# Rebuilding the preparation of a vision tower's first stage: x fetched at once, parameters fetched as they lie and turned by TensorE, tables made between the first steps

## The chip, the cores and the metric

The kernel runs on one core of a Trainium2 chip, in one launch. The metric is the device time of an execution in microseconds; lower is better. Everything is float32, and matrix products on TensorE are either float32 or float32 split into two parts (type `fp32r`).

## The reference, cut to what matters

64 images of 3x112x112 go through a tower: a convolutional tokenizer, then an attention block and a soft mixture of experts, each followed by a layer norm. The change is in the tokenizer alone, in how its parameters reach the chip:

```python
x = gelu(bn(conv(x, w0, 1, 1), s0, b0))                        # 3 -> 12 channels, 3x3
# 49 regions of 16x16, each with its own weights (49*12 channels in all):
y = gelu(bn(conv(xr, wdw, 1, 1, groups=49*12), sdw, bdw))      # depthwise 3x3
y = bn(conv(y, wpw, 1, 0, groups=49), spw, bpw)                # pointwise 12 -> 12
x = gelu(y + xr)
x = gelu(bn(conv(x, w1, 4, 0), s1, b1))                        # 12 -> 48, 4x4 stride 4
x = gelu(bn(conv(x, w2, 2, 0), s2, b2))                        # 48 -> 48, 2x2 stride 2
x = bn(conv(x, w3, 2, 0), s3, b3)                              # 48 -> 192, 2x2 stride 2
# -> 49 tokens of 192 per image, then
h = layernorm(h + attention(h)); h = layernorm(h + soft_moe(h))
```

## The kernel before, in words

`tower` calls three phases in turn: `conv_phase`, `attention_phase`, `ffn_phase`. Only `conv_phase` is touched. Five engines run their own programs in it and meet by semaphores: SP issues DMAs, ACT (ScalarE), POOL (GpSimd), DVE (VectorE) and PE (TensorE).

The work is 49 steps, one per region, seven regions to a row of the picture. In step r, PE runs `first_conv(r)` (L637: 18 matmuls, L639: 9 matmuls, 512 columns each) into one set of PSUM banks, `depthwise(r-1)` (L661) and `pointwise(r-3)` (L678), and every seven steps `strided_conv` (L702) and two smaller convolutions. ACT applies the Gelus, DVE splits x into two parts (`split`, L512 and L514), builds the depthwise matrices (L531 to L539) from the table TAB and the pointwise matrices (L552 to L562) from the table TQ, and adds (L572). SP moves the output of each step between partitions (GQ<-G, DQ<-D) and fetches the next row of x during the first six steps of a row.

Before step 0 comes the preparation, all of which is over before the first step starts. ACT's queue issues 24 small DMAs (`param`, L261), several of which gather single elements: the depthwise weights, wpw and spw, as [12 channels x regions]. POOL clears X (L354) and after that builds the identity matrix, the selector matrices SEL and a mask, and zeroes buffers; XT is zeroed whole (L390). SP issues x only after L354 (`sp.wait_ge(x_cleared, 1)`). DVE waits for `CST_MASKS` on POOL, builds masks (L412 to L434), waits for all 24 parameter DMAs, scales the parameters and waits for each own instruction before the next:

```python
            dve.wait_ge(cst, CST_MASKS)
            ...
            dve.wait_ge(par, 16 * NPAR)
```

PE waits for `SCALED`, then spreads parameters over partitions by multiplying with SEL: w0 and b0 (L594, L596), the depthwise table (L599), the pointwise table (L601, L613), and, after DVE has copied these, transposes w1, w2, w3 (L605 to L608) and spreads w1 (L620). DVE copies every result out of PSUM, and PE and ACT both wait for the last of these copies (`PREP_DONE`). What is built: W0 and W0B (first convolution), TAB and TBD (depthwise), TQ and TQB (pointwise), W1, W2, W3 (strided convolutions).

Of the kernel before, what the change touches and what calls it, by code (L numbers as in the profile page):

```python
# [72 lines left out]
def conv_phase(nc, a, XT, Y1, ident):  # L73

    x = a["x"]
    with ExitStack() as ctx:
# [42 lines left out]
        SEL = space[0:C2, 4480:5632].rearrange("p (s n) -> p s n", n=P)  # L119
# [7 lines left out]
        s12 = raw[0:CH, 2471:2471 + REGIONS + 588]  # L127
# [16 lines left out]
        w2p = early[0:C2, 1152:1664].rearrange("o (y x c) -> o y x c", x=2, y=2)  # L144
        w3p = early[0:96, 1664:2176].rearrange("o (h x c) -> o h x c", h=2, x=2)

        CST_MASKS, CST_DONE = 21, 27
        SCALED = 46
        COPIED = SCALED + 1 + 15 + 2 + 2 + 4 + 7
        TRANSPOSED = COPIED + 6  # L150
        PREP_DONE = TRANSPOSED + 3
        HALVES = ((0, NP // 2), (NP // 2, NP))

        BANKS = bank_sets()

        x_cleared = sem("x_cleared")
        x_loaded = sem("x_loaded")
        x_hi = sem("x_hi")
        x_split = sem("x_split")
        par = sem("par")  # L160
# [3 lines left out]
        tr = sem("tr")  # L164
# [20 lines left out]
        NPAR = 24  # L185
# [16 lines left out]
        def _(sp):  # L202
            def image_rows(gy, h, c):
# [36 lines left out]
            for step in range(REGIONS + 1):  # L240
# [4 lines left out]
                if gy < GRID - 1 and g < 6:  # L245
                    if g == 0:
                        sp.wait_ge(x_split, GRID * gy + 1)
                        sp.wait_ge(x_cleared, 2)
                    image_rows(gy + 1, g // CIN, g % CIN)
# [9 lines left out]
        def _(act):  # L259
            def param(dst, src):  # L260
                act.dma_start(dst, src, allow_slow_non_contiguous=True).then_inc(par, 16)  # L261

            param(w0s[:, :, :], a["w0"].rearrange("o c a b -> c o (a b)"))
            param(s0s[:, :], a["s0"].rearrange("(a o) -> a o", a=1).broadcast_to([CIN, CH]))
            param(T12[:, O_DW:O_BDW].rearrange("c (r t) -> c r t", t=9), a["wdw"].rearrange("(r c) u a b -> c r (u a b)", c=CH))
            param(s12[:, 0:REGIONS], a["sdw"].rearrange("(r c) -> c r", c=CH))
            param(T12[:, O_BDW:O_PW], a["bdw"].rearrange("(r c) -> c r", c=CH))
            param(T12[:, O_BPW:TW], a["bpw"].rearrange("(r c) -> c r", c=CH))
            param(T12[:, O_PW:O_BPW], a["wpw"].rearrange("q c u v -> c (q u v)"))
            param(s12[:, REGIONS:], a["spw"].rearrange("(a q) -> a q", a=1).broadcast_to([CH, 588]))  # L270
            param(b0s[:, :], a["b0"].rearrange("(c u) -> c u", u=1))
            param(w1s[:, :], a["w1"].rearrange("o c a b -> o (c a b)"))
            param(w2s[:, :], a["w2"].rearrange("o c a b -> o (c a b)"))
            param(w3s[:, :, :], a["w3"].rearrange("(h o) c a b -> o h (c a b)", h=2))
            param(s123[0:C2, 0:1], a["s1"].rearrange("(c u) -> c u", u=1))
            param(s123[0:C2, 1:2], a["s2"].rearrange("(c u) -> c u", u=1))
            param(s123[:, 2:4], a["s3"].rearrange("(h o) -> o h", h=2))
            param(b3v[:, :], a["b3"].rearrange("(h o) -> o h", h=2))
            for b, name in ((b1v, "b1"), (b2v, "b2")):
# [1528 lines left out]
```

## Time and profile before

| | us |
|---|---|
| median of 3 runs (lowest, highest) | 2438.48 (2432.73, 2440.76) |
| the profiled execution, its own time | 2440.75 |
| its span in the trace | 2439.0 |

| busy over the span | PE | PEld | DVE | ACT | POOL |
|---|---|---|---|---|---|
| us | 2310.7 | 1582.4 | 1274.8 | 1165.8 | 174.1 |
| share | 95% | 65% | 52% | 48% | 7% |

PE is the busiest engine over the whole span. Busy shares are averages over stages with different limits; the first slices of the page (61 us each) show PE at 2 and 8 tenths where every later slice has 8 or 9. PEld is TensorE's loading of weights, which lies beside its matmuls. DMA engines are busy in the first third (the tokenizer) and nearly idle after it.

### The profile page before, as it was taken

To read this page: it belongs to the slowest core of one execution; us is meant where nothing else is said; L and a number is where in the kernel's file an instruction comes from. 1 tells how busy PE (TensorE), PEld (TensorE's weight loads), DVE (VectorE), ACT (ScalarE), POOL (GpSimd) and SP (SyncE) were. 2 spreads that over 40 slices of the span, in tenths; PEclk is the share of its full clock that TensorE was granted. 3 is DMA by queue.
4 is the path that set the end of the run, shared out by engine and by line. 5 is a ranking of instruction groups with operands and counts; after the bars stand their busy time and mean duration, and the time that the engine had idled before them with its cause. 6 is when DMAs were issued, how large, how long until landed. Compare 5 with 4: busy or idle time off the path is not lost.

```text
span 2439.0 us, 53933 instructions
## 1 busy us (share of the span) xinstructions
PE 2310.7 (95%) x20515; PEld 1582.4 (65%) x20515; DVE 1274.8 (52%) x3166; ACT 1165.8 (48%) x1703; POOL 174.1 (7%) x283
## 2 busy tenths in 40 slices
PE   2889999999998987999999999999999999999998
PEld 1445555555554775777777777777777777777776
DVE  5333433434333564555555555555555555555554
ACT  0354655555554653444544544544454454454443
POOL 4000000000000250000000000000000000000000
PEclk9999999999999998999999999999999999999999
DMA  5799998999875400000000000000000000000000
GB/s 29 92 146 126 131 125 132 128 127 132 118 119 77 115 1 1 2 4 1 1 1 2 1 1 2 1 1 2 1 1 1 2 1 1 2 1 1 2 1 3
DMA packets 67613, 99.97 MB, mean 41 GB/s; under 512 B 45873, under 2 KB 53586, under 8 KB 67487
## 3 DMA queue, kind: packets, MB, share of 16 engines
q1 hardware_dynamic: 56664, 97.87, 27.1%
q10 hardware_dynamic: 10825, 0.31, 0.8%
q8 instruction: 94, 1.54, 0.4%
q14 instruction: 30, 0.25, 0.1%
HBM read 18.58 MB, written 2.41 MB: 9 GB/s over the span
## 4 chain that ended last, share of the span: by engine, by line
PE 52%; ACT 6%; issue 2%; DVE 1%; ACTq 0%; POOL 0%; POOLq 0%; DVEq 0%
PE psf L1586 13%; PE psf L1576 12%; PE psf L1619 10%; PE psf L1600 8%; PE psf L1611 4%; PE psf L1592 3%; ACT L1663 2%; ACT L1658 2%; ACT C L1655 1%; PE psf L1616 1%; PE psf L1625 1%; ACT HF L1663 1%; PE psf L1628 1%; DVE ZT L1741 1%; ACT LT L1658 0%
## 5 line engine op out<-in xcount | busy, mean ns | idle before, releaser
L1663 ACT ACTIVATE HF<-psf 128x768 f32<-128x768 f32 x512 | 387.1, 808 | 258.5 <-PE psf L1576 258.1
L1586 PE MATMUL psf<-HF,CT 128*64 128x384 f32 x2048 | 386.8, 499 | 0.3 <-DVE YT L1711 0.3
L1576 PE MATMUL psf<-R,FD 64*128 64x384 f32 x3072 | 338.6, 352 | 7.5 <-ACT HF L1663 7.5
L1619 PEld LDWEIGHTS psf<-FW,YT 128*128 128x128 f32 (+1 forms) x1280 | 212.5, 189 | 135.1 <-issue 133.1
L1619 PE MATMUL psf<-FW,YT 128*128 128x384 f32 (+1 forms) x1280 | 294.9, 360 | 1.8 <-DVE LT L1727 1.8
L572 DVE SCALAR_TENSOR_TENSOR GQ<-ps,TQB,GQ 128x512 f32<-128x512 f32 x147 | 101.6, 745 | 370.6 <-PE ps L678 370.6
L1600 PE MATMUL psf<-FW,ZT 128*128 128x192 f32 x1536 | 291.9, 325 | 0.7 <-DVE ZT L1741 0.7
L1576 PEld LDWEIGHTS psf<-R,FD 64*128 64x128 f32 x3072 | 256.2, 185 | 52.8 <-issue 37.2
L1649 ACT ACTIVATE R<-psf 128x384 fp32r<-128x384 f32 x256 | 125.9, 492 | 297.2 <-PE psf L1619 297.2
L1738 DVE COPY ZS<-psf 128x384 f32<-128x384 f32 x256 | 142.6, 557 | 237.7 <-PE psf L1586 236.4
L1702 DVE TENSOR_TENSOR R<-psf,R 128x384 fp32r<-128x384 f32 x256 | 142.7, 558 | 237.4 <-ACT R L1649 234.7
L1600 PEld LDWEIGHTS psf<-FW,ZT 128*128 128x128 f32 x1536 | 260.5, 189 | 2.7 <-issue 1.8
L1586 PEld LDWEIGHTS psf<-HF,CT 128*64 128x64 f32 x2048 | 124.3, 136 | 156.2 <-issue 155.9
L309 ACT ACTIVATE GQ<-GQ 128x512 f32<-128x512 f32 x147 | 157.8, 1136 | 45.4 <-DVE GQ L572 45.3
L1741 DVE COPY ZT<-psf 128x384 f32<-128x384 f32 x256 | 142.5, 557 | 56.7 <-PE psf L1592 38.0
L678 PE MATMUL ps<-DQ,WP 32*32 32x512 f32 x2744 | 156.8, 593 | 6.0 <-issue 5.1
L661 PE MATMUL ps<-G,WD 32*32 32x480 f32 (+1 forms) x3528 | 152.6, 577 | 2.4 <-issue 2.4
L291 ACT ACTIVATE G<-ps,b0v 128x512 f32<-128x512 f32 x147 | 90.4, 685 | 118.4 <-PE ps L639 118.4
L637 PE MATMUL ps<-XS,W 54*128 54x512 f32 x882 | 134.0, 448 | 13.6 <-issue 7.9
L637 PEld LDWEIGHTS ps<-XS,W 54*128 54x128 f32 x882 | 86.3, 198 | 76.5 <-issue 53.5
L639 PE MATMUL ps<-XS,W0B 118*128 118x512 f32 x441 | 130.9, 444 | 0.0
L1651 ACT ACTIVATE FD<-psf 128x256 fp32r<-128x256 f32 x128 | 49.3, 385 | 165.7 <-PE psf L1628 165.7
(244 smaller groups left out, 2712.7 us busy)
## 6 DMA issues: line engine op xcount, KB each, us to landing
GQ<-G SPq DMA_DIRECT2D x196, 192.0 KB, 5.2
DQ<-D SPq DMA_DIRECT2D x100, 192.0 KB, 7.2
DQ<-Y SPq DMA_DIRECT2D x96, 192.0 KB, 7.5
X<-in_x SPq DMA_DIRECT2D x42, 224.0 KB, 8.4
out_tokens<-fo SPq DMA_DIRECT2D x64, 36.8 KB
FW<-in_fw SPq DMA_DIRECT2D x1, 2304.0 KB, 11.2
RAW<-in_fw SPq DMA_DIRECT2D x4, 384.0 KB, 4.9
RAW<-in_fw SPq DMA_DIRECT2D x8, 192.0 KB, 3.5
```

Source lines behind the costliest of these rows:

```text
L309: act.activation(dst, src, ACT.Gelu).then_inc(g3, 1)
L637: mm(ps[:, base + h, :], W0[rows, pw, kx, :], XS[rows, r % 2, px, :, kx:kx + RS], start=(n == 0), stop=(n == 8))
L661: ins = mm(out, WD[of, r % 2, t, kx, :], v, start=(kx == 1), stop=(kx == 2))
L678: ins = mm(ps[of:of + 32, base + to, :], WP[m, r % 2, w, :], DQ[m, r % 2, NREG * src:NREG * src + NREG], start=start, stop=stop)
L1576: ins = mm(ps[:, HB + 2 * c + img, 0:HH], D[IMG[img], e % 2, pd, P * c:P * c + P], R[IMG[img], e % 2, pr, cols], start=(n == 0), stop=(n = ...
L1586: ins = mm(ps[IMG[img], ZB, 0:HH], CT[:, i // 2 % 2, c, IMG[img]], HF[:, 2 * (i % 2) + c, img, :], start=(c == 0), stop=(c == 1))
L1600: ins = mm(ps[:, OB, 0:E], ZT[:, i % 2, x, :], W2[:, 3 * i + x, :], start=(i + x == 0), stop=(i == STAGES - 1 and x == 2))
L1619: ins = mm(b[:, 0:HH], YT[0:rows, s, py, :], W1[0:rows, pw, HH * i:HH * i + HH], start=(n == 0), stop=(n == 4))
L1663: act.activation(HF[:, 2 * (i % 2) + c, :, :], ps[:, HB + 2 * c:HB + 2 * c + 2, 0:HH], ACT.Gelu_apprx_tanh).then_inc(h_act, 1)
L1702: dve.tensor_tensor(R[:, e % 2, 1, cols], b[:, 0:HH], R[:, e % 2, 0, cols].bitcast(F32), ALU.subtract).then_inc(m_cp, 1)
L1738: dve.tensor_copy(ZS[:, i % 2, :], ps[:, ZB, 0:HH]).then_inc(z_cp, 1)
L1741: dve.tensor_copy(ZT[:, i % 2, :, :], b[:, 0:3 * P].rearrange("p (x n) -> p x n", n=P)).then_inc(m_cp, 1)
```

## The change

All in `conv_phase`. The start:

- DVE instead of POOL clears X, and only its edge columns and the 32 partitions that hold no complete input (two memsets). The rows above the picture come by DMA from a zero row. SP issues x after the first of these memsets, as 18 DMAs instead of 12. The second slot of X and XT are zeroed by POOL once the first depthwise matrices are made, and of XT only what no token fills.
- Parameters of the regions are fetched in 6 DMAs with the region as partition (`NAT`, 49 x 300), scaled there by DVE, turned by 23 transposes on PE into T12, copied by ACT. The parameters of w1 to w3 and the later biases (15 DMAs) go to SP's queue behind x.
- ACT zeroes W0B, W1, WP, W2, W3 and a part of GQ, and takes the copies out of PSUM from DVE. T12, TAB and TBD are made before step 0.
- TAB and TQ now have the region as inner index, so DVE reads them with a step of 49 elements.
- W0's masks are multiplied in for three taps at once (5 instructions of 576 instead of 15 of 192), and many waits of DVE for itself go.

Moved between the first steps: DVE's masks behind the second `split`; the pointwise table in three parts, in steps 0 and 1; the turning of w1 to w3 in step 3; the spreading of w1 in step 4.

```diff
@@ SP
+                else:
+                    sp.dma_start(dst[p:p + 1], zrow[0:1, :].unsqueeze(1).broadcast_to([1, HALF, SIDE])).then_inc(x_loaded, 16)
...
             sp.wait_ge(x_cleared, 1)
-            for h in range(2):
+            for h in (1, 0):
                 for c in range(CIN):
+                    if h == 0 and c == 1:
+                        sp.wait_ge(x_cleared, 2)
                     image_rows(0, h, c)
...
@@ ACT
-            param(T12[:, O_DW:O_BDW].rearrange("c (r t) -> c r t", t=9), a["wdw"].rearrange("(r c) u a b -> c r (u a b)", c=CH))
-            param(T12[:, O_PW:O_BPW], a["wpw"].rearrange("q c u v -> c (q u v)"))
...
+            param(NAT[:, N_DW:N_SDW], a["wdw"].rearrange("(r c) u a b -> r (c u a b)", c=CH), par_nat)
+            param(NAT[:, N_PW:N_SPW], a["wpw"].rearrange("(r o) c u v -> r (o c u v)", o=CH), par_nat)
+            for at, name in ((N_SDW, "sdw"), (N_BDW, "bdw"), (N_SPW, "spw"), (N_BPW, "bpw")):
+                param(NAT[:, at:at + CH], a[name].rearrange("(r c) -> r c", c=CH), par_nat)
...
+            act.wait_ge(nat_mm, 1)
+            for bank, lo, hi in ((3, 0, 490), (4, 490, 980), (5, 980, TW)):
+                act.activation(T12[:, lo:hi], ps[0:CH, bank, 0:hi - lo], ACT.Copy).then_inc(t12_cp, 1)
+            act.wait_ge(tab_mm, 1)
+            for t in range(3):
+                act.activation(TAB[:, t, :], ps[:, t // 2, 0:O_BDW], ACT.Copy)
+            for t, bank, lo in ((0, 0, O_BDW), (2, 1, O_BDW), (1, 2, 0)):
+                ins = act.activation(TBD[:, t, :], ps[:, bank, lo:lo + REGIONS], ACT.Copy)
+            ins.then_inc(tab_cp, 1)
...
@@ POOL
-            pool.memset(X[:, 0, :, :], 0.0).then_inc(x_cleared, 1)
...
-            step(pool.memset(XT[:, :, :, :], 0.0))
+            pool.wait_ge(wd_ok, 1)
+            pool.memset(X[32:64, 1, :, 1:1 + SIDE], 0.0).then_inc(x_second, 1)
+            pool.wait_ge(x_second, 1)
+            step(pool.memset(XT[0:96, :, :, :].rearrange("p o b (i n) -> p (o b i) n", i=2)[:, :, TOKENS:SLOT], 0.0))
...
@@ DVE
+            dve.memset(X[:, :, :, 0:XW:XW - 1], 0.0).then_inc(x_cleared, 1)
+            dve.memset(X[32:64, 0, :, 1:1 + SIDE], 0.0).then_inc(x_cleared, 1)
+            dve.wait_ge(cst, CST_IDENT)
...
+            dve.wait_ge(par_nat, 16 * 6)
+            v = NAT[:, N_DW:N_SDW].rearrange("r (c t) -> r c t", t=9)
+            step(dve.tensor_tensor(v, v, NAT[:, N_SDW:N_BDW].unsqueeze(2).broadcast_to([REGIONS, CH, 9]), ALU.mult), False)
...
+                if r == 0:
+                    dve.wait_ge(tab_cp, 1)
                 for dy in range(3):
-                    at = 9 * r + 3 * dy
-                    ins = dve.tensor_tensor(MD[:, dy], TAB[:, :, at:at + 3].unsqueeze(3).broadcast_to([P, 3, 3, RS]),
+                    at = 3 * dy * REGIONS + r
+                    ins = dve.tensor_tensor(MD[:, dy], TAB[:, :, at:at + 2 * REGIONS + 1:REGIONS].unsqueeze(3).broadcast_to([P, 3, 3, RS]),
...
@@ PE
+            pe.wait_ge(prep, NAT_OK)
+            natural = ident[0:REGIONS, 0:REGIONS]
+            for t in range(9):
+                nc.tensor.transpose(ps[0:CH, 3, REGIONS * t:REGIONS * t + REGIONS], NAT[:, N_DW + t:N_DW + t + 9 * (CH - 1) + 1:9], natural)
...
+            def pointwise_table(k):
+                if k == 0:
+                    pe.wait_ge(prep, W0_OK)
+                    pe.wait_ge(cst, CST_MASKS)
+                wait(pe, tq_cp, k)
+                for j, (lo, hi) in enumerate(HALVES):
+                    ins = mm(ps[:, 6 + j, 0:hi - lo], SEL[0:CH, 6 + k, :], T12[:, O_PW + lo:O_PW + hi], start=True, stop=True)
...
             for step in range(LAST_STEP + 1):
                 if step < REGIONS:
                     first_conv(step)
+                if step < 2:
+                    pointwise_table(step)
+                if step == 3:
+                    small_weights()
+                if step == 4:
+                    strided_weights()
...
                 if 1 <= step <= REGIONS:
                     depthwise(step - 1)
+                if step == 1:
+                    pointwise_table(2)
```

PE's program, from the end of the preparation to the first depthwise step, before (L620 spreads w1; L637 and L639 are the first convolution; L661 is depthwise):

```order
L613 MATMUL ps<-Y 128x294 x2
L615 MATMUL ps<-Y 128x49 x2
L620 MATMUL ps<-Y 128x192 [waits prep]
L620 MATMUL ps<-Y 128x192 x2
L637 MATMUL ps<-XS,W 128x512 [waits x_split,prep]
L637 MATMUL ps<-XS,W 128x512 x17
L639 MATMUL ps<-XS,W0B 128x512 x9
L637 MATMUL ps<-XS,W 128x512 [waits c0_act,x_split]
L637 MATMUL ps<-XS,W 128x512 x17
L639 MATMUL ps<-XS,W0B 128x512 x9
L661 MATMUL ps<-G,WD 32x512 [waits c0_act,wd_ok]
```

And in the change (L665 and L668 spread the depthwise table; L716 and L718 are the first convolution, L677 is a part of the pointwise table, L740 depthwise):

```order
L665 MATMUL ps<-Y,GQ 128x490
L668 MATMUL ps<-Y,GQ 32x49 x4
L716 MATMUL ps<-XS,W 128x512 [waits x_split,tab_cp,prep]
L716 MATMUL ps<-XS,W 128x512 x17
L718 MATMUL ps<-XS,W0B 128x512 x9
L677 MATMUL ps<-Y,GQ 128x294 [waits cst,prep]
L677 MATMUL ps<-Y,GQ 128x294
L716 MATMUL ps<-XS,W 128x512 [waits c0_act,x_split]
L716 MATMUL ps<-XS,W 128x512 x17
L718 MATMUL ps<-XS,W0B 128x512 x9
L677 MATMUL ps<-Y,GQ 128x294 [waits tq_cp]
L677 MATMUL ps<-Y,GQ 128x294
```

The pointwise table has moved from ahead of the first convolution to behind it, and the first convolution now waits for the copied depthwise table (`tab_cp`).

ACT's program around its first Gelu, before (L261 issues parameter DMAs, L291 is the first Gelu):

```order
L261 DMA b2v<-in_b 48x1
L261 DMA b2v<-in_b 16x1
L291 ACT_TABLE_LOAD [waits c0_mm]
L291 ACTIVATE G<-ps,b0v 128x32x16 [waits prep]
L291 ACTIVATE G<-ps,b0v 128x32x16 x2
```

And in the change (L316 copies T12, L319 and L321 TAB and TBD, L348 is the first Gelu, L326 copies TQ):

```order
L316 ACTIVATE Y<-ps 12x490 [waits nat_mm]
L316 ACTIVATE Y<-ps 12x490
L316 ACTIVATE Y<-ps 12x147
L319 ACTIVATE TAB<-ps 128x441 [waits tab_mm]
L319 ACTIVATE TAB<-ps 128x441 x2
L321 ACTIVATE TBD<-ps 128x49 x3
L348 ACT_TABLE_LOAD
L348 ACTIVATE G<-ps,b0v 128x32x16 [waits c0_mm]
L348 ACTIVATE G<-ps,b0v 128x32x16 x2
L326 ACTIVATE TQ<-ps 128x588 [waits tq_mm]
```

The load of the Gelu table stood behind the wait for the first convolution and now stands ahead of it.

## Rows read from the trace of the kernel before

**Rows 1.** Stretches: from:to, length, busy us (instructions), granted clock, DMA share, GB/s.

```profile
0.00:66.90 66.90, 17.21 (x52) 11.03 (x53) 40.05 (x92) 0.00 (x0) 26.02 (x33) 1.00 0.50 27
66.90:850.00 783.10, 743.12 (x10164) 432.85 (x10164) 320.22 (x1047) 414.68 (x569) 16.77 (x19) 0.97 0.83 122
```

**Rows 2.** Timeline of the preparation: start, length, engine, line, tile, count, idle before.

```profile
0.94 3.13 POOL L354 MEMSET X<- 118x3648 f32 x1
...
4.10 0.39 SPq L208 DMA_DIRECT2D X<-in_x  x1
...
4.56 21.82 ACTq L261 DMA_DIRECT2D Y<-in_spw  x1
...
6.32 5.20 POOL L350 TENSOR_SCALAR_AFFINE_SELECT Y<-Y 12x128 f32<-12x128 f32 x11
...
14.20 0.72 DVE L412 TENSOR_REDUCE mY<-ident 128x16 f32<-128x128 f32 x2 [14.20 <-POOL W L384]
...
15.60 6.93 POOL L390 MEMSET XT<- 97x8192 f32 x1
...
16.00 0.82 DVE L417 TENSOR_TENSOR mX<-mX,ident 118x18 f32<-118x18 f32 x4
...
17.04 9.31 DVE L421 COPY mYL<-mY 128x16 f32<-128x16 f32 x3
...
33.14 0.55 DVE L427 COPY GQ<-mX 64x128 f32<-64x128 f32 x2
...
39.42 0.72 PE L594 MATMUL ps<-w0c,Y 3*118 3x108 f32 x2 [39.42 <-DVE GQ L451]
...
39.94 0.88 PE L596 MATMUL ps<-b0s,Y 12*128 12x1 f32 x4
...
40.69 1.98 PE L599 MATMUL ps<-Y 12*128 12x490 f32 x2
...
42.46 2.16 PE L601 MATMUL ps<-Y 12*128 12x294 f32 x4
...
48.06 0.55 DVE L472 CAST W<-GQ 118x384 fp32r<-118x384 f32 x1
...
53.95 0.52 PE L605 MATMUL ps<-ident,Y 48*48 48x48 f32 x4 [5.73 <-DVE TQ L485]
...
59.16 0.92 PE L615 MATMUL ps<-Y 12*128 12x49 f32 x4
...
62.27 2.29 PE L620 MATMUL ps<-Y 48*128 48x192 f32 x6 [2.19 <-DVE TQB L495]
```

**Rows 3.** DMA queues from 0 to 40 us: packets, MB, share of 16 engines.

```profile
q10 hardware_dynamic: 10825, 0.31, 46.2%
q1 hardware_dynamic: 3456, 1.46, 37.5%
```

**Rows 4.** Timeline of the first steps, from the first convolution on.

```profile
66.02 0.76 DVE L514 TENSOR_TENSOR XS<-X,XS 118x576 fp32r<-118x576 f32 x1
...
66.92 4.21 PE L637 MATMUL ps<-XS,W 54*128 54x512 f32 x18 [2.36 <-DVE XS L514]
...
74.52 1.28 ACT L291 ACT_TABLE_LOAD   x1 [74.52 <-PE ps L639]
...
75.81 1.85 ACT L291 ACTIVATE G<-ps,b0v 128x512 f32<-128x512 f32 x3
...
77.80 4.21 PE L637 MATMUL ps<-XS,W 54*128 54x512 f32 x18 [3.37 <-ACT G L291]
...
88.03 2.59 PE L637 MATMUL ps<-XS,W 54*128 54x512 f32 x18
```

**Rows 5.** Stretches in the first steps, columns as in rows 1.

```profile
78.00:82.00 4.00, 4.00 (x19) 2.88 (x19) 0.00 (x0) 0.00 (x0) 0.00 (x0) 0.50 0.87 149
112.00:141.00 29.00, 19.22 (x277) 9.96 (x283) 6.90 (x25) 11.48 (x16) 0.00 (x0) 0.88 1.07 145
```

**Rows 6.** Lines of DVE from 66.9 to 850 us: busy us, mean ns, idle before.

```profile
L531 DVE TENSOR_TENSOR MD<-TAB,mYL 128x144 f32<-128x144 f32 x147 | 36.2, 301 | 3.7 <-PE ps L661 3.7
```

More of the change, by code:

```diff
@@ L286, in first_gelu, with strided_weights @@
+            def strided_weights():
+                act.wait_ge(w1_mm, 1)
+                for x in range(3):
+                    v = ps[:, 6 + (x + 1) // 2, 256 * (x // 2):256 * (x // 2) + 4 * C2].rearrange("p (k o) -> p k o", k=4)
+                    act.activation(W1[:, x, :, 0:C2], v, ACT.Copy).then_inc(w1_cp, 1)
             def first_gelu(r):
@@ L468, in _ @@
-            zeros = zero_row[0:KS, 0:1].unsqueeze(1).broadcast_to([KS, 3, P])
-            for part in range(2):
-                step(dve.tensor_copy(W0B[:, part, :, :], zeros))
+            for dy in range(3):
+                m = mXF[:, dy].unsqueeze(1).broadcast_to([KS, 3, CH, RS])
+                w = w0r[:, dy].unsqueeze(3).broadcast_to([KS, 3, CH, RS])
+                if dy == 0:
+                    step(dve.tensor_tensor(X0, w, m, ALU.mult))
+                else:
+                    step(dve.tensor_tensor(X1, w, m, ALU.mult))
+                    step(dve.tensor_tensor(X0, X0, X1, ALU.add))
@@ L476, in _ @@
                 step(dve.tensor_copy(hi, v))
-                step(dve.tensor_tensor(W0B[r, 1, :, 64 * h:64 * h + 64], v, hi.bitcast(F32), ALU.subtract))
-            dve.wait_ge(tr, 2)
-            for t in range(3):
-                step(dve.tensor_copy(TAB[:, t, :], ps[:, t // 2, 0:O_BDW]), False)
-            for t in (0, 2):
-                step(dve.tensor_copy(TBD[:, t, :], ps[:, t // 2, O_BDW:O_PW]), False)
-            for k in range(2):
-                step(dve.tensor_copy(TQ[:, k, :].rearrange("p (s n) -> p s n", s=2), ps[:, 2 + 2 * k:4 + 2 * k, 0:NP // 2]), False)
@@ L547, in pointwise_matrices @@
                 wait(dve, pw_mm, 3 * (r - 1))
-                natural, turned, both = (TQ[:, k, CH * r:CH * r + CH] for k in range(3))
+                if r == 0:
+                    dve.wait_ge(tq_cp, 3)
+                natural, turned, both = (TQ[:, k, r:r + REGIONS * (CH - 1) + 1:REGIONS] for k in range(3))
                 def block(i, rows_, lo, n_):
@@ L575, in _ @@
             split(0)
-            for step in range(LAST_STEP + 1):
-                if step + 1 < REGIONS:
-                    split(step + 1)
-                if step < REGIONS:
-                    depthwise_matrices(step)
-                if 2 <= step <= REGIONS + 1:
-                    pointwise_matrices(step - 2)
-                if step >= 3:
-                    add(step - 3)
-                if step >= 12 and step % GRID == 5:
-                    tokens(step // GRID - 1)
+            split(1)
+            masks()
+            for at in range(LAST_STEP + 1):
+                if 1 <= at < REGIONS - 1:
+                    split(at + 1)
+                if at < REGIONS:
+                    depthwise_matrices(at)
+                if at == 1:
+                    small_scaled()
+                if 2 <= at <= REGIONS + 1:
+                    pointwise_matrices(at - 2)
+                if at >= 3:
+                    add(at - 3)
+                if at >= 12 and at % GRID == 5:
+                    tokens(at // GRID - 1)
             tokens(GRID - 1)
@@ L625, in first_conv, with strided_weights @@
+            def strided_weights():
+                pe.wait_ge(w_cp, 1)
+                for x in range(3):
+                    lo = 256 * (x // 2)
+                    ins = mm(ps[:, 6 + (x + 1) // 2, lo:lo + 4 * C2], SEL[:, 3 + x, :], w1t[:, :, :].rearrange("p k o -> p (k o)"),
+                             start=True, stop=True)
+                ins.then_inc(w1_mm, 1)
             def first_conv(r):
                 base = BANKS["c0", r]
+                if r == 0:
+                    pe.wait_ge(prep, W0_OK)
+                    pe.wait_ge(tab_cp, 1)
```

293 lines of the change are left out of this document (156 added, 137 removed).

## The prediction, made before the result was known

> **What bounds the kernel now.** I read the stretches first. The kernel has a preparation of 66.9 us and then 783 us of convolution steps, in which PE is busy for 743 us [rows 1]; the rest is not touched. In the preparation PE is busy for 17.2 of 66.9 us and DVE for 40.1 [rows 1]: no engine is full, the stretch is a chain of waits. The steps are bound by PE. So whatever brings the first matmul of the steps (66.92) [rows 4] forward moves everything behind it by as much, and whatever PE gets to do in the steps is to be subtracted.
>
> The timeline then shows what the chain is made of [rows 2]. POOL clears X until 4.07, and x is issued only at 4.10. DVE starts at 14.20, released by POOL. From 17.04 on, three copies of 16 elements take 9.31 us while POOL's 6.93 us memset of XT runs. The small parameter gathers hold ACT's queue for 21.82 us in one issue. PE starts at 39.42. By the DMA queues, the parameters are 10825 packets for 0.31 MB and take 46.2% of 16 engines over 40 us, which is 18.5 us of all engines; x is 3456 packets and 37.5%, which is 15.0 us [rows 3]. Parameters cost more DMA time than x, and x lands late because of them.
>
> The 9.31 us are a case for the Trainium skill, page "SBUF — State Buffer", section "Who interferes with whom": DVE copies in their two-port mode and any GpSimd operation take one pair of ports in turn, and the second blocks for the whole instruction. The trace agrees. By that rule POOL's late memsets could hold up DVE again in the first steps; that is priced below from rows.
>
> **When the first matmul can start after the change.** Three chains meet there. I work them out from durations of the same or the nearest operation.
>
> DVE and PE, tables. DVE starts at about 0.8 (POOL's first instruction is at 0.94). Edge memset 0.3; memset of 3584 elements, which no row shows on DVE: at best like the cast of 384 elements without its fixed part, say 2 us, at worst 4, I take 3.4, near POOL's 3.13 for 3648 [rows 2]. That is 4.5. Five additions for mX at 0.2 = 1.0 (four took 0.82). Fifteen copies for the mask: the pair of the large kind took 0.55, so 0.23 a piece = 3.4, plus 1.0 for meeting POOL's short operations (0.47 each by 5.20 for 11). 9.9. w0c 0.3, the scaling of NAT 0.6: 10.8. PE meanwhile does w0 and b0 in 1.4 (39.42 to 40.82) and then 23 transposes. Four of 48x48 took 0.52, so 0.13 each, 3.0; if they ran at the pace of the 12x490 products' weight loads, 0.3 each, 7. I take 3.0: PE at 14.8. ACT copies 490, 490 and 147 columns: by 1.85 for three of 512 [rows 4] 1.6 in all, 16.4. PE spreads the depthwise table, 2 x 1.98 and 0.4 = 4.4, 20.8. ACT copies three of 441 and three of 49: 1.7 + 0.6, 23.1. Four handovers at 0.1: **23.5**. Bounds 20.5 (memset 2, no meeting with POOL) and 28.5.
>
> DVE, W0. From w0's product (11.5), five operations on 576 elements at 0.79 (0.76 [rows 4] and a gap), then W0 and W0B 2.5, then the first split 1.2: 19.2. Not last.
>
> x. Its packets need 15.0 us of all engines [rows 3]. Issued from 1.2 on, flowing a microsecond later, beside 0.3 thousand packets of parameters instead of 10.8 thousand: 17.5. The other end is what the trace shows with the crowd in place, the last issue at about 16 and 12 us to land: 28. I take 17.5, since the crowd is gone, so 18.7 with the split. Not last. Late parameters (15 DMAs on SP, some 7 us of issuing) stand between x and the first residual move; that move is due only after the first Gelu, past 32, so they are hidden; uncovered they would cost these 7 us.
>
> So the start moves from 66.92 to 23.5: **-43.4** (-46.4 to -38.4).
>
> **What changes in the steps.**
>
> Gap after the first convolution. Before, PE stood still for 3.37 us: the Gelu table load of 1.28 and the Gelu of 1.85 lie between [rows 4]. Now the load is ahead of the wait, under the convolution, and PE does the first part of the pointwise table (2.16 [rows 2]) in the gap of 2.1 that remains. The second convolution starts at 2.3 behind the first instead of 3.37: **-1.0** (-1.3 to 0).
>
> Clock. The second convolution ran its 18 matmuls in 4.21, at granted clock 0.50 (1.2 GHz) [rows 5], and the third in 2.59 [rows 4]; the gap of 3.37 stood ahead of it. With the gap filled I expect the second at the fast level of 2.4 GHz, about 5.1 instead of 7.2 with its second half: **-2.2** (0 to -2.2).
>
> Pointwise table, parts 2 and 3, with the biases: 2.16 + 2.16 + 0.92 = 5.2 on PE at the pace of the preparation [rows 2]. If the fast clock holds, about half of that. Both are in PE's way, since behind each stands work that is ready: **+3.5** (2.7 to 5.2). ACT copies are in time: part 2 is copied while PE does the first depthwise step.
>
> w1 to w3. 0.52 for four transposes, and eight more in about 2.6, then 2.29 for L620: 5.4; at the fast level some 3. **+4.0** (3.0 to 5.4).
>
> Given back. From 112 to 141, PE is idle 9.8 of 29 us, with the DMA share at 1.07 and the clock down to 0.88 on average [rows 5]. DMA sets the pace there, and work of PE ahead of it lets the DMAs catch up. What was late is partly so still, since the DMAs also start sooner relative to the steps. **-2** (-5 to +4).
>
> Costed at nothing: DVE's masks (about 4.5 us) lie under the first convolution of 7.5 us, and the depthwise matrices follow at about 27.5, needed at 23.5 + 7.5 + 2.3 + 5.1 = 38.4, when the second convolution ends. If that cover were gone, it would be those 4.5. POOL's late memsets (3.1, 1.6 and 3.5 us by 6.93 for 8192 elements) run from 27.5 to 36; the cast of the third split may be held until then, so the split is over at 37.2; its convolution is due behind the second one, two parts of the table and a depthwise step, past 42. Five microseconds of cover.
>
> **Sum.** -43.4 - 1.0 - 2.2 + 3.5 + 4.0 - 2 = -41.1. From the profiled execution's own 2440.75 that is 2399.6. That execution stood 2.3 above the median of the runs shown (2438.48), so I predict 2397.5.
>
> **Rivals.**
>
> Late x (or parameters). x lands at 26 to 28, as before, and the start is at 28 to 29: 5.5 us later, 2403. For it: 18 issues at about 0.55 each take 10 us, and DMAs of x took 12 to land. Against: 18.5 us of parameter packets are gone.
>
> No clock, nothing given back. PE's moved work is all at the slow pace and in the way, and the second convolution too: 5.2 + 5.4 = 10.6 for the tables and w1 to w3 instead of 7.5, so +3.1, +2.2 for the clock, +2 for the stall: 2405. For it: the tables use 12 of 128 rows and the fast level was never shown with them. If the stall also grows by 4, 2409.
>
> More given back. The 9.8 us of idle time take 5 of PE's new work, and the start is at 21: 2392.
>
> Strided tables, the other sign. DVE now reads TAB and TQ with a step of 49 elements in every step of 49. L531 costs 36.2 us in all [rows 6]; the pointwise matrices cost about as much. If both doubled and all of it were in the way, that is +72: 2470. It decides from 42/49 = 0.86 us per step in PE's way. Against: DVE is busy 320 of 783 us [rows 1], so a step has 9 us to spare, and each table element is repeated 16 or 4 times before the next is read. The Trainium skill speaks against the change here: "SBUF — State Buffer", section "Door 1: The DMA port swizzle", notes that accesses beyond a line of 16 bytes pay a penalty, so a step of more than 4 float32 is not free. No row here shows it; by that rule L531 would lengthen by some share of its 301 ns, and with the cover the sum would stay.
>
> The change not doing what it says: the first matmul still near 60, because a wait of the preparation is left on the path (2432 to 2438). The order of instructions shows nothing of the kind.
>
> **How the numbers follow.** My forecast (2391 to 2402) 0.60; late x 0.14; no clock, nothing given back 0.14; more given back 0.08; not doing what it says 0.02; strided tables or another loss 0.02. The range 2388 to 2410 takes in all but the last two and the tails. A measurement of this kernel tells 0.3%, 7.3 us, from no change; only the last two cases reach above 2431: faster 0.97, same 0.015, slower 0.015.
>
> **What would show it.** The first matmul of the first convolution at 20 to 28 us, released by ACT's table copies; x landed before 20; no ACT table load between the first two convolutions; the second convolution's 18 matmuls in 2.6 us; L531's successor near 301 ns. A start later than 30, or steps 0 to 6 longer by more than 9 us, would make it wrong.

## The result and the profile after

| | before | changed |
|---|---|---|
| median of 4 runs, us (lowest, highest) | 2435.61 (2428.04, 2440.76) | 2398.59 (2394.91, 2401.38) |
| the profiled execution, its own time | 2440.75 | 2399.79 |
| its span in the trace | 2439.0 | 2397.8 |
| PE busy | 2310.7 | 2311.5 |

The ratio is 0.9843 with a 95% interval of [0.9817, 0.9869]: 37 us faster by the medians, 41 us by the two profiled executions. PE has as much work as before; it starts it earlier.

Stretches of the changed kernel, columns as in [rows 1]. The first three cut the span at the start of the first convolution of step 0 (22.58) and of step 48 (696.24); the others are used below.

```profile
0.00:22.50 22.50, 7.40 (x41) 4.49 (x41) 15.55 (x41) 9.18 (x17) 6.28 (x23) 1.00 1.01 82
22.50:696.20 673.70, 650.66 (x9058) 376.53 (x9058) 279.55 (x935) 353.58 (x487) 8.50 (x3) 0.96 0.89 126
696.20:2397.80 1701.60, 1653.46 (x11440) 1205.09 (x11439) 962.61 (x2167) 813.71 (x1225) 147.79 (x250) 0.99 0.03 8
66.10:105.20 39.10, 36.84 (x472) 21.76 (x471) 16.02 (x52) 21.56 (x30) 0.00 (x0) 0.91 1.07 163
33.00:51.00 18.00, 18.00 (x148) 11.38 (x157) 9.74 (x32) 5.23 (x10) 4.15 (x2) 0.84 0.98 134
46.00:48.00 2.00, 2.00 (x9) 1.16 (x6) 0.03 (x1) 0.00 (x0) 0.00 (x0) 0.50 1.06 102
```

The same cuts of the kernel before, behind its preparation, and its steps 4 to 6:

```profile
66.90:737.40 670.50, 640.29 (x9026) 366.50 (x9026) 271.73 (x909) 351.64 (x478) 0.00 (x0) 0.97 0.89 126
737.40:2439.00 1701.60, 1653.17 (x11440) 1204.86 (x11439) 963.05 (x2167) 814.19 (x1225) 148.06 (x250) 0.99 0.04 8
107.10:152.70 45.60, 35.82 (x469) 19.22 (x465) 15.16 (x47) 20.75 (x27) 0.00 (x0) 0.93 1.08 151
```

The preparation fell from 66.9 us [rows 1] to 22.5, the 48 steps grew by 3.2 although PE does 10.4 us more in them, and the last 1701.6 us did not move at all. So the gain was made in the first 23 us, and the question inside the steps is only who paid for the added work.

Timeline of the changed kernel (columns as in [rows 2]), preparation and first steps:

```profile
0.96 0.20 POOL L421 MEMSET ident<- 128x128 f32 x1
1.26 0.39 SPq L224 DMA_DIRECT2D X<-in_x  x1
2.03 3.04 DVE L470 MEMSET X<- 32x3584 f32 x1 [0.80 <-issue]
...
11.24 0.26 DVE L489 TENSOR_TENSOR Y<-Y 49x108 f32<-49x108 f32 x1 [1.50 <-DMA Y<-in_bpw]
...
15.11 3.63 PE L665 MATMUL ps<-Y,GQ 12*128 12x490 f32 x4 [1.29 <-ACT Y L316]
...
19.13 1.40 ACT L319 ACTIVATE TAB<-ps 128x441 f32<-128x441 f32 x3 [4.07 <-PE ps L668]
20.40 0.44 ACT L321 ACTIVATE TBD<-ps 128x49 f32<-128x49 f32 x3
20.86 1.28 ACT L348 ACT_TABLE_LOAD   x1
21.18 0.46 DVE L557 CAST XS<-X 118x576 fp32r<-118x576 f32 x1 [2.96 <-DMA X<-in_x]
21.68 0.76 DVE L559 TENSOR_TENSOR XS<-X,XS 118x576 fp32r<-118x576 f32 x1
22.58 4.21 PE L716 MATMUL ps<-XS,W 54*128 54x512 f32 x18 [3.52 <-DVE XS L559]
...
29.98 1.25 PE L677 MATMUL ps<-Y,GQ 12*128 12x294 f32 x4
...
38.44 1.25 PE L677 MATMUL ps<-Y,GQ 12*128 12x294 f32 x4
...
44.22 3.31 PE L716 MATMUL ps<-XS,W 54*128 54x512 f32 x18
47.45 3.21 PE L718 MATMUL ps<-XS,W0B 118*128 118x512 f32 x9
...
155.16 3.85 PE L782 MATMUL ps<-GQ,W 32*64 32x384 f32 x74
163.62 5.20 PE L782 MATMUL ps<-GQ,W 32*64 32x384 f32 x54 [4.62 <-issue]
```

Read beside [rows 2, 4]: x is issued at 1.26 instead of 4.10. Nothing of DVE waits for POOL's long memsets. ACT copies the depthwise table until 20.84. The Gelu table load, at 74.52 and behind a wait before, is at 20.86 and under one. But the last wait of the start is not for the tables: DVE waited 2.96 us for x, the split came after it, and PE started when it was done.

The DMA queues of the changed kernel from 0 to 24 us, columns as in [rows 3], show what x had to pass:

```profile
q1 hardware_dynamic: 5008, 1.77, 90.2%
q10 hardware_dynamic: 405, 0.06, 4.1%
```

The 10825 small packets [rows 3] are gone, and 405 are left. Yet the engines are nearly full over the stretch (90.2% and 4.1%), since x now starts at once and the later parameters share SP's queue (q1).

The strided table read, the rival of the other sign, over the same stretch of the steps (columns as in [rows 6]):

```profile
L578 DVE TENSOR_TENSOR MD<-TAB,mYL 128x144 f32<-128x144 f32 x147 | 36.2, 301 | 4.8 <-PE ps L740 4.8
```

301 ns before and 301 ns after. The note in the Trainium skill ("SBUF — State Buffer", section "Door 1: The DMA port swizzle") that reads beyond a line of 16 bytes pay a penalty did not show here, with a step of 49 float32. This is a mild test of it: each element of the table is read 16 times in a row before the next, and what a step costs when every read takes it is not shown.

### The profile page after: what moved, and what is told of

It is laid out like the page before. It is cut to its first block, busy times and chain, and to the rows that moved or that the text cites. A ratio compares the mean times of both kernels' runs of the same rounds, so it can differ in the third digit from the quotient of the medians.

```text
span 2397.8 us, 53994 instructions
## 1 busy us (share of the span) xinstructions
PE 2311.5 (96%) x20538; PEld 1586.1 (66%) x20538; DVE 1257.7 (52%) x3141; ACT 1176.5 (49%) x1729; POOL 162.6 (7%) x276
## 4 chain that ended last, share of the span: by engine, by line
PE 53%; ACT 6%; issue 2%; DVE 1%; ACTq 0%; POOL 0%; POOLq 0%; DVEq 0%
PE psf L1674 14%; PE psf L1664 12%; PE psf L1707 10%; PE psf L1688 8%; PE psf L1699 4%; PE psf L1680 3%; ACT L1751 2%; ACT L1746 2%; ACT C L1743 1%; PE psf L1704 1%; PE psf L1713 1%; ACT HF L1751 1%; PE psf L1716 1%; DVE ZT L1829 1%; ACT LT L1746 0%
## 5 line engine op out<-in xcount | busy, mean ns | idle before, releaser
L366 ACT ACTIVATE GQ<-GQ 128x512 f32<-128x512 f32 x147 | 157.7, 1138 | 41.4 <-DVE GQ L621 41.2
L740 PE MATMUL ps<-G,WD 32*32 32x480 f32 (+1 forms) x3528 | 154.3, 586 | 0.0
L348 ACT ACTIVATE G<-ps,b0v 128x512 f32<-128x512 f32 x147 | 90.3, 684 | 118.9 <-PE ps L718 118.9
L716 PE MATMUL ps<-XS,W 54*128 54x512 f32 x882 | 134.1, 449 | 4.4 <-DVE XS L559 3.5
L716 PEld LDWEIGHTS ps<-XS,W 54*128 54x128 f32 x882 | 86.9, 200 | 66.8 <-issue 44.0
L782 PE MATMUL ps<-GQ,W 32*64 32x512 f32 (+1 forms) x1792 | 108.1, 590 | 22.6 <-issue 17.1
## 6 DMA issues: line engine op xcount, KB each, us to landing
FW<-in_fw SPq DMA_DIRECT2D x1, 2304.0 KB, 11.4
```

The source lines that it names most:

```text
L366: act.activation(dst, src, ACT.Gelu).then_inc(g3, 1)
L716: mm(ps[:, base + h, :], W0[rows, pw, kx, :], XS[rows, r % 2, px, :, kx:kx + RS], start=(n == 0), stop=(n == 8))
L740: ins = mm(out, WD[of, r % 2, t, kx, :], v, start=(kx == 1), stop=(kx == 2))
```

## The experiments

All twelve, by the start of step 0's first convolution and the lengths of three parts of the trace. Steps 0 to 6 and 7 to 47 are counted from first convolution to first convolution; the rest of the kernel is 1701 to 1703 us in each. "Stop" says behind how many of the 128 matmuls of step 10's strided convolution (L702, in the change L782) PE stands still. Ratios are to the kernel before, run on the same chip.

| kernel | median us | ratio | start | steps 0-6 | steps 7-47 | stop |
|---|---|---|---|---|---|---|
| before | 2435.61 | 1 | 66.92 | 85.8 | 584.6 | 99 |
| b_pool_late | 2437.76 | 1.0005 [0.999, 1.002] | 66.82 | 83.4 | 584.0 | |
| b_contig | 2436.61 | 1.0007 [0.9993, 1.0022] | 66.93 | 85.6 | 580.1 | |
| b_both | 2424.69 | 0.9955 [0.9941, 0.997] | 55.33 | 85.8 | 582.4 | |
| b_pad50 | 2437.63 | 0.9999 [0.9986, 1.0012] | 66.92 | 84.5 | 584.0 | 74 |
| changed | 2398.59 | 0.9843 [0.9817, 0.9869] | 22.58 | 82.6 | 591.0 | 74 |
| a_again | 2396.61 | 0.9851 [0.9825, 0.9878] | 23.02 | 83.4 | 586.5 | 74 |
| a_pad98 | 2410.34 | 0.988 [0.9853, 0.9907] | 26.45 | 79.3 | 604.5 | 25 |
| a_pad206 | 2414.7 | 0.9902 [0.9876, 0.9928] | 43.09 | 87.3 | 582.6 | 99 |
| a_all_ahead | 2410.92 | 0.9896 [0.9869, 0.9922] | 34.03 | 82.8 | 588.2 | |
| a_shift | 2407.36 | 0.9889 [0.9869, 0.9908] | 22.82 | 85.7 | 593.4 | 2 |
| a_bigfirst | 2399.38 | 0.9865 [0.9834, 0.9895] | 25.10 | 81.2 | 591.0 | |
| a_noparts | 2397.35 | 0.9845 [0.9819, 0.9871] | 22.97 | 81.6 | 587.7 | |
| a_best | 2408.0 | 0.9889 [0.9871, 0.9908] | 26.47 | 82.8 | 596.0 | 2 |

**Why the preparation was long: two causes that hide each other.** Three kernels take parts of the change to the kernel before. `b_pool_late` moves POOL's long memsets (two of XT, and the one of the second slot of X) behind the first depthwise matrices. In part:

```diff
-            step(pool.memset(XT[:, :, :, :], 0.0))
             ...
+            pool.wait_ge(wd_ok, 1)
+            pool.memset(X[:, 1, :, :], 0.0).then_inc(x_cleared, 1)
+            pool.wait_ge(x_cleared, 2)
+            step(pool.memset(XT[:, :, :, :], 0.0))
```

> The kernel before, with POOL's two memsets of XT and the one of the second slot of X moved behind the first depthwise matrices; nothing else. Theory (two chains of equal length meet at DVE's wait for the parameters): DVE's masks end near 24 us instead of 35.4, but the small gathers land near 36 as before, so the first convolution stays within 1 us of 66.9 and the time within 1 us. Rival (DVE's chain is the path): it starts 11.6 us earlier (9.31 - 0.6 and 3.46 - 0.55), near 55.

The masks were over at 23.8 instead of 35.4, and the start stayed at 66.82. DVE's timeline says why, in the brackets:

```profile
35.34 0.61 DVE L440 TENSOR_TENSOR Y<-Y 12x441 f32<-12x441 f32 x1 [11.52 <-DMA b2v<-in_b]
```

It now waits 11.52 us for the parameters. The last of them (b2v) is issued behind the gather of spw, which holds ACT's queue for 21.89 us. `b_contig` takes the other half alone, parameters as they lie (12 consecutive rows each, so its tables hold the values in a wrong order):

```diff
-            param(s12[:, 0:REGIONS], a["sdw"].rearrange("(r c) -> c r", c=CH))
+            param(s12[:, 0:REGIONS], a["sdw"].rearrange("(c r) -> c r", c=CH))
```

(and the like for wdw, bdw, bpw and wpw)

> The kernel before, with wdw, sdw, bdw, bpw and wpw fetched as they lie in memory, 12 rows of consecutive elements, so that the regions' tables get the right bytes in the wrong order; nothing else. Theory (two chains meet): parameters land by 20 us, x by 20, and DVE's masks still end at 35 because of POOL's memsets, so the first convolution stays within 1 us of 66.9. Rival (parameters are the path): it starts 10 us or more earlier.

The start stayed at 66.93. The parameters were issued by 12.6 us instead of 34, in 1477 packets instead of 10825, but DVE's copies were held by POOL as before:

```profile
17.03 9.31 DVE L421 COPY mYL<-mY 128x16 f32<-128x16 f32 x3
```

`b_both` has both edits.

> The two edits together: POOL's late memsets, and wdw, sdw, bdw, bpw and wpw fetched as they lie (tables in the wrong order); nothing else. Theory (two chains meet): now DVE's chain moves, the first convolution starts 10 to 12 us earlier, near 55.5, and the time falls by as much, ratio 0.995. Rival (either alone brings its gain): no more than the better of the two alone.

```profile
17.03 0.61 DVE L423 COPY mYL<-mY 128x16 f32<-128x16 f32 x3
...
23.85 0.61 DVE L440 TENSOR_TENSOR Y<-Y 12x441 f32<-12x441 f32 x1
```

Three copies take 0.61 us instead of 9.31 when no POOL memset runs beside them (the case of the Trainium skill's "SBUF — State Buffer", section "Who interferes with whom", and the trace agrees), and the scaling starts 11.5 us earlier, without a wait. The start moved by 11.6, and the time by 11 (0.0045 of 2436). Each half alone is worth nothing, since the other cause ends within 0.1 us of it. Of the change's 44.3 us at the start, these two causes account for 11.6. The tables, the strided weights and the masks that no longer stand ahead of step 0 account for another 11.4 (`a_all_ahead`, below). The last 21 us no run takes apart: DVE starts at 0.90 instead of 14.20, W0 takes fewer instructions, and ACT takes the copies.

**The table work in the steps.** `a_again` is the changed kernel once more, to see which features of its trace repeat.

> The changed kernel once more, for how its stages repeat. If the 41 us are the start alone, the first matmul of the first convolution lies at 22 to 23 us again and the ratio to the kernel before is 0.983 to 0.985. If the idle pieces of TensorE in the strided steps (steps 7 to 45) are systematic, the eleventh step starts at 168.8 us again; if they are chance, it moves by 1 us or more and the idle pieces lie in other steps.

The median is 2396.61, the start 23.02, the ratio 0.9851 (just outside what was expected), and all stops lie behind the same matmuls (4.34, 4.26, 3.69 and 3.65 us at the first four strided convolutions, against 4.62, 4.26, 3.69 and 3.65). Steps 7 to 47 differ by 4.5 us between two executions of one program (591.0 and 586.5), so differences of that size there tell nothing.

`a_all_ahead` puts the pointwise table, w1 to w3 and the masks back ahead of step 0:

```diff
+            for k in range(3):
+                pointwise_table(k)
+            small_weights()
+            strided_weights()
             ...
-                if step < 2:
-                    pointwise_table(step)
```

> The changed kernel with all three parts of the pointwise table, the turning and the spreading of w1 to w3 and DVE's masks put back ahead of the first split, none of it between steps. Theory (between the steps they cost their PE time only): the first convolution starts at 34 us instead of 22.6 (three parts with their copies 9, w1 to w3 about 5, less what lies beside DVE), the steps up to the seventh are 6 us shorter, and the time is 5 to 6 us longer, 2404. Rival A (PE's work has to be done either way, so the place is worth nothing): within 1 us. Rival B (the steps hide it all): 11 us longer.

The start came 11.45 us later, as worked out, but steps 0 to 6 did not get shorter: 82.8 against 82.6 us. Here is that stretch of it, with PE busy for 71.68 of 82.80 us and the DMA share near full:

```profile
34.00:116.80 82.80, 71.68 (x849) 42.47 (x848) 25.39 (x86) 35.73 (x52) 5.05 (x2) 0.92 0.94 125
```

So the work that the change puts into the first steps lengthens them by nothing. That DMA sets their length is the reading of this stretch, where PE is idle for 11.1 us under a DMA share of 0.94. Moving the work ahead cost 9 to 12 us (span 2407.0 against 2397.8 and 2395.2). That is more than my theory's 5 to 6 and is rival B, that the steps hide it all. It is also the mechanism of the prediction's rival "more given back".

`a_noparts` leaves the second and third part of the pointwise table out, with 16 instructions in their place so that the stops keep their places:

```diff
+                if k:
+                    pe.nop().then_inc(tq_mm, 1)
+                    return
```

> The changed kernel without the second and third part of the pointwise table: the regions' turned and summed tables are copies of the first part; the instruction count is made up with 16 that raise semaphores. Theory (products over 12 rows do not hold TensorE's clock): the fall of the granted clock to 0.50 between 46 and 49 us is gone, the third first convolution takes 2.6 + 2.6 instead of 3.3 + 3.2 us, and with the 3.0 us of the products left out, the third first convolution ends 4.4 us earlier relative to the second. Rival (the fall is due to the gap before or to chance): it falls again, and 3.0 us earlier is all.

Locally it did more than was expected: from the second to the third convolution 8.04 us instead of 12.14, and the third took 5.1 instead of 6.4. But the second convolution too was fast in this execution (2.57 us for its 18 matmuls, 3.90 in the changed kernel), although no product was left out ahead of it, so 1.3 of the 4.1 us is not the products' doing. Then PE stopped for 4.11 us until 69.0, and at step 7 only 1.0 us of the gain is left. The median is the changed kernel's. This is the same answer from the other side: take PE work away and the DMAs take the time.

**The clock.** At 46 to 48 us of the changed kernel the granted clock is 0.50 (1.2 GHz), the last of its stretches above, and the third convolution, which lies there, took 3.31 and 3.21 us for its halves instead of 2.6. The first convolution at 22.58 took 4.21 us for its 18 matmuls, as long as the second of the kernel before at a granted clock of 0.50 [rows 5]. The clock column reads 1.00 there, so its level is inferred from that time alone:

```profile
22.58:26.72 4.14, 4.14 (x18) 3.02 (x18) 3.93 (x23) 0.00 (x0) 0.00 (x0) 1.00 0.01 2
```

PE was busy for 18.00 of the 18.00 us from 33 to 51 around it. `a_noparts` in the same slice:

```profile
46.00:48.00 2.00, 2.00 (x60) 0.92 (x43) 0.44 (x1) 1.03 (x2) 0.00 (x0) 1.00 1.07 101
```

It holds 1.00 there, without the products of 12 rows. `a_best` fills the wait ahead of step 0 with eight products of the identity matrix, and has other edits, told below:

```diff
+            pe.wait_ge(prep, W0_OK)
+            for _warm in range(8):
+                mm(ps[:, 6, 0:P], ident[:, :], ident[:, :], start=True, stop=True)
```

> Three things together on the changed kernel: the large DMAs of x first, 8 float32 products of the identity by itself (128 rows) on PE while it waits for the table copies, and 56 small transposes at the start, with the 8 products again 144 recorded instructions. Expected by the theories: first matmul at 21.1, its 18 matmuls in 2.6 instead of 4.2 us and the next 9 in 2.6 instead of 3.3 (clock at 2.4 GHz), stops as in the kernel with 72 transposes; 2384. Rivals: the products delay the first matmul, or the clock stays low; then no more than the 72 transposes alone bring, 2388.

```profile
22.89 3.64 PE L680 MATMUL ps<-ident 128*128 128x128 f32 x16
...
26.47 2.58 PE L727 MATMUL ps<-XS,W 54*128 54x512 f32 x18
```

With PE at work in the wait, the first convolution ran its 18 matmuls in 2.58 us instead of 4.21, and the second and third in 2.58 too, although the 12-row products stood between them. The third convolution was fast (2.6 us for its 18 matmuls) in `a_shift` and `a_pad98` too, which hold all the products. So these products alone do not bring the clock down. What does is open: the changed kernel fell there twice (0.50 and, in `a_again`, 0.55 at 46 to 48), `a_bigfirst` as well (0.64), `a_noparts`, `a_best`, `a_shift` and `a_pad98` did not. As a whole `a_best` missed its forecast of 2384: it took 2408.0. Its start came at 26.47 instead of 21.1, because it shares the late parameters of `a_bigfirst` and because the eight products ended only then, 1.7 us behind the table copies.

**x and the parameters at the start.** `a_bigfirst` issues the six large DMAs of x ahead of the twelve small ones.

```diff
-            for h in (1, 0):
-                for c in range(CIN):
+            for part in range(2):
+                for h in (1, 0):
+                    for c in range(CIN):
```

> The changed kernel with the six large DMAs of x issued ahead of the twelve small ones. Theory (x is last at the start, by its rows of zeros and edges in the queue): the large ones are issued by 6.5 instead of 11 us, x lands at 18 to 19 instead of 21.1, and the first matmul is released by ACT's table copies at 21.0 to 21.2, 1.5 us earlier than 22.6. Rival (x is bound by its 15 us of packets however issued): x lands within 0.5 us of 21.1 and the start stays.

The expectation failed: the start is 2.5 us later, not earlier. The first parts of DVE's and PE's timelines say where it went:

```profile
15.40 0.26 DVE L493 TENSOR_TENSOR Y<-Y 49x108 f32<-49x108 f32 x1 [5.65 <-DMA Y<-in_bpw]
...
22.41 0.46 DVE L561 CAST XS<-X 118x576 fp32r<-118x576 f32 x1
...
19.27 3.63 PE L669 MATMUL ps<-Y,GQ 12*128 12x490 f32 x4 [1.29 <-ACT Y L320]
```

DVE no longer waits for x (no bracket at 22.41), but it waits 5.65 us instead of 1.50 for the parameters of the regions, which come by another queue. They land 4.2 us later, and the tables with them. The likely reading is that the engines got to the parameters earlier with the small DMAs of x between the large ones; only the landing was measured. The time is the same (2399.38).

**PE's stops.** The profile of both kernels shows PE standing still with the releaser "issue" in the middle of a convolution. Counting every instruction that the trace records on PE (matmuls, weight loads, and the few that only handle semaphores), such stops come behind 961 and 1217 instructions in the change, behind 961, 1217 and 1473 before, and later always a multiple of 256 further on. All stops of 3 us and more fall where the DMA share just before is 0.9 or more; one of 2.58 us (before, at 614) came with 0.51. The edits `a_pad98`, `a_pad206` and `b_pad50` add that many instructions that only raise a semaphore at PE's start; `a_shift` adds 72 small transposes (144 instructions) there.

```diff
+            for _pad in range(98):
+                pe.nop().then_inc(padded, 1)
```

> The changed kernel with 98 instructions that only raise an unused semaphore put at the start of PE's program, where PE waits anyway. Theory (PE stands still at every 254th of its recorded instructions when these are used up fast): the stops that lie at the 75th matmul of the strided convolution move to its 26th; the instructions between two stops then include a first convolution, so the stops in steps 11, 18, 25 and 32 shrink from 4.6, 4.3, 3.7, 3.7 us to under 2 each, and the time falls by 3 to 8 us. Rival (the stops belong to the strided convolution and its transfers, wherever the count stands): they stay at the 75th matmul and the time stays within 1 us, or grows by what the added instructions cost.

> The same with 206 added instructions, which with 50 fewer is a whole period of 256: the count stands as in the kernel before. Theory: the stops are at the 100th matmul of the strided convolution again, of 3.5, 2.6, 1.2 us as before, and those in steps 4 to 6 grow to 2.4, 5.3 and 1.6; in sum within 3 us of the changed kernel. Rival: as in the changed kernel, at the 75th.

> The kernel before with 50 such instructions. Theory: its stops in the strided convolution go from the 100th to the 75th matmul and grow to 4.6, 4.3, 3.7, 3.7 us, those in steps 4 to 6 shrink from 9.3 to about 2.3 us in sum, and the time stays within 3 us. Rival: no stop moves.

The fixed count was right; it is 256 with the semaphore instructions, not the 254 of the expectation. 50, 98 and 206 instructions are 25, 49 and 103 matmuls with their loads, and the stop moves from behind 99 to behind 74 in the kernel before, and from 74 to 25 and (one period of 128 further on) to 99 in the changed one. The kernel before:

```profile
202.73 5.11 PE L702 MATMUL ps<-GQ,W 32*64 32x384 f32 x99
211.30 2.86 PE L702 MATMUL ps<-GQ,W 32*64 32x384 f32 x29 [3.46 <-issue]
```

`b_pad50`:

```profile
201.39 3.85 PE L705 MATMUL ps<-GQ,W 32*64 32x384 f32 x74
209.80 5.39 PE L705 MATMUL ps<-GQ,W 32*64 32x384 f32 x54 [4.57 <-issue]
```

`a_pad98`:

```profile
158.64 1.52 PE L785 MATMUL ps<-GQ,W 32*64 32x384 f32 x25
166.03 9.13 PE L785 MATMUL ps<-GQ,W 32*64 32x384 f32 x103 [5.87 <-issue]
```

`a_pad206`:

```profile
181.89 5.11 PE L785 MATMUL ps<-GQ,W 32*64 32x384 f32 x99
189.92 2.85 PE L785 MATMUL ps<-GQ,W 32*64 32x384 f32 x29 [2.92 <-issue]
```

My size was wrong. In `a_pad98` I expected stops under 2 us, and they are 5 to 6, with steps 7 to 47 at 604.5. `a_pad206` came out at 2414.7, not within 3 us of the changed kernel: its 206 instructions kept PE busy until 32.6, and the start moved by 20.5 us. `b_pad50` kept its time, but its stops in steps 4 to 6 sum to 8.3 us, not 2.3. Look at when the stop ends, counted from the start of the convolution: 8.6, 8.4, 7.4 and 8.0 us in the four kernels. The end hardly moves; the earlier in the convolution the count falls, the longer PE stands.

What PE waits for stands in the DMA records. The queues of the changed kernel from 160 to 162 us, within the stop that ends at 163.62 (columns as in [rows 3]):

```profile
q1 hardware_dynamic: 121, 0.23, 95.9%
q8 instruction: 1, 0.02, 5.7%
```

Queue q8 is of the kind "instruction" and brings packets of 16384 bytes. Up to 740 us the changed kernel has 77 of them, and PE begins 77 blocks of 256 recorded instructions; the kernel before has 71 and 71. The packet above runs from 160.55 to 162.37, and PE goes on 1.25 us later. So it is with every such stop in all fourteen traces: 136 of them up to 780 us, each ending 0.9 to 1.6 us behind the end of such a packet. PE stands still because its next 256 instructions come late, by the same DMA engines that q1 keeps at 95.9%. This is shown by the times; no run takes these packets or the traffic beside them away, and why a packet starts when it does stays open.

> The changed kernel with 72 transposes of 32x32 of the identity at the start of PE's program, in its idle time before 9.8 us; they use 144 recorded instructions, and their result is not read. The stops seen so far end 7.4 to 8.6 us after the start of the strided convolution wherever the count stands in it. Theory (the stop ends when the transfers queued before it are through, so it costs least when the count lies behind the strided convolution): the stops of steps 11, 18, 25 and 32 move from the 75th matmul to behind the 128th, that is into the next first convolution, and shrink from 4.6, 4.3, 3.7, 3.7 to 0.5 to 2.5 us; the first matmul stays at 22.6, the steps shrink by 8 to 14 us, 2388. Rival: the stop keeps its length wherever it lies, and the time stays within 3 us of 2398.

```profile
158.56 0.85 PE L785 MATMUL ps<-GQ,W 32*64 32x384 f32 x2
163.82 8.47 PE L785 MATMUL ps<-GQ,W 32*64 32x384 f32 x126 [4.41 <-issue]
```

This one failed by its arithmetic (2407.36 against the expected 2388): with 128 matmuls and a period of 128, no shift takes the stop out of the convolution. It fell behind the second matmul and ended 5.3 us behind the start of the convolution, so the end does move when the count falls this early. `a_best` has 56 such transposes, the eight products and the order of `a_bigfirst`, and its stops lie there too: steps 7 to 47 took 596.0 us. Its first convolution gained 2.4 us, but steps 0 to 6 as a whole took 82.8, as in the changed kernel. No version was faster than the changed kernel by more than its repeats differ (2398.59 and 2396.61).

## Why the prediction was right, point by point

The prediction put the profiled execution at 2399.6 and the median at 2397.5; they are 2399.79 and 2398.59. All differences below are between the profiled executions.

| term | predicted | measured | from |
|---|---|---|---|
| start of step 0 | -43.4 | -44.3 | 66.92 to 22.58 |
| gap behind the first convolution | -1.0 | -1.4 | 10.88 to 9.50 |
| clock | -2.2 | about +0.5 | second convolution -0.8, third +1.3 |
| pointwise table, parts 2 and 3 | +3.5 | +3.0 | 1.25 + 1.25 + 0.54 |
| w1 to w3 | +4.0 | +3.9 | 1.9 (L687 to L690) + 1.97 (L697) |
| given back | -2 | -2.8 | the rest: -9.2 in steps 0 to 6, +6.4 in 7 to 47 |
| sum | -41.1 | -41.1 | 41.2 by the spans, 41.0 by the times |

The agreement of the sums to 0.1 us is luck: the clock term missed by 2.7 us and the others together by as much the other way, and two executions of one program differ by 2.6 us in their spans. Of the five signs that the prediction named, two held in full: no table load stood between the first convolutions, and L578 took 301 ns. The start lay in 20 to 28, but it was released by DVE's split and not by ACT, x landed at 21.15 and not before 20, and the second convolution took 3.90 us and not 2.6.

- Start: right in size, but for a chain that was not last. The tables were done at 20.84, 2.7 us earlier than I had them. That was not gained on DVE, which waited 1.50 us for the parameters of the regions, a wait that I had at nothing, and ended their scaling at 11.72 instead of 10.8. It was gained behind it: the 23 transposes took 2.1 instead of 3.0, ACT's copies 1.2 and 1.7 instead of 1.6 and 2.3, the table's products 3.95 instead of 4.4. x landed at 21.15, not 17.5. I had taken its 15.0 us of packets at full rate and nothing beside them, but q1 alone carried 5008 packets up to 24 us instead of 3456, with the rows of zeros and the later parameters; which of these held x up is not shown. The two errors met within 1 us. The rival "late x" had the right place and too large a price: x held the start by about 1.6 us.
- Gap: confirmed. The table load is at 20.86, and the second convolution waits 0.84 us for the Gelu instead of 3.37, behind 1.25 us of the pointwise table.
- Clock: this step failed. I expected a filled gap to bring the second convolution to the fast level. It took 3.90 and 2.60 us for its two halves (7.2 together before), and the third, fast before, fell to 0.50 with PE busy in every slice. In five other runs the same gap was filled: the 18 matmuls took 2.57 and 2.58 us in `a_noparts`, `a_pad98` and `a_bigfirst`, but 3.93 in `a_again` and 4.21 in `a_pad206`, so a filled gap does not decide it.
- Pointwise table and w1 to w3: confirmed in place and size. 12-row products ran at 0.31 us each there instead of 0.54 [rows 2].
- Given back: the sum was right, its parts were not in it. In steps 4 to 6, PE stood still for 9.8 us of 45.6 before and for 2.3 of 39.1 now (the stretches 107.10:152.70 and 66.10:105.20). `a_all_ahead` shows that the whole of the added work is hidden in steps 0 to 6, not a third of it. Steps 7 to 47 gave 6.4 back. In `a_again` it is 1.9, so up to 4.5 of it may be the execution. Part of it is the place of the stops: summed over steps 7 to 47 they are 15.3 us before, 18.4 after and 13.9 in `a_pad206`. But `b_pad50` has the new place too, at 17.9 us of stops, and its steps are not longer (584.0). So how much of the 6.4 the stops cost stays open.
- Costed at nothing: the cover held. POOL's late memsets did hold DVE, the cast at 30.09 took 1.90 us instead of 0.46 and a scaling at 34.67 took 2.64 instead of 0.31, and no convolution waited for either. Strided tables: 301 ns, no cost.

## What to carry to other kernels

A preparation of several causes has to be changed as a whole: when two chains end within 0.1 us of each other, each fix alone measures as nothing, and the pair is worth what the next chain leaves. Work of the busiest engine was free here in a stretch where it stood still under full DMA, so tables are well made there, once the first steps' own needs are met. An idle time of PE with the releaser "issue" is worth a look at the queues of the kind "instruction": what is late may be the program itself. And when x and parameters share the DMA engines at the start, moving one forward moves the other back: ask which of the two the first matmul waits for last.

## What the runs showed of the hardware

- PE's stops lie multiples of 256 recorded instructions apart and last up to 6.1 us under full DMA (5.87 and 6.11 in `a_pad98`). All 136 of them end 0.9 to 1.6 us behind a 16384-byte packet of the queue of kind "instruction". Added instructions move them; what they cost depends on how early in the waiting convolution they fall, and the 98 instructions of `a_pad98` made the kernel 12 us slower by the medians, of which the start explains 3.9.
- An instruction of PE that only raises a semaphore took about 0.155 us: 206 of them kept PE from its first matmul until 32.6 us.
- The granted clock fell to 0.50 with PE busy in every slice before it (46 to 48 us of the changed kernel), and not in `a_noparts`, `a_best`, `a_shift` or `a_pad98`.
- DVE's reads with a step of 49 float32, each element read 16 times in a row, cost nothing over dense ones (301 ns for 144 elements).
- 10825 small packets, 29 bytes each on average, took 18.5 us of all 16 DMA engines for 0.31 MB; x took 15.0 us for 1.46 MB [rows 3].
